# Attention in finer tiles: 32-row score tiles, 32-column value products, a four-bank ring and a new order of stages

**Profiler page.** The page is one execution under the profiler, slowest core; times in us unless marked ns, Lnnn a source line. Parts: engine busy times, 40 slices in busy tenths (PEclk is TensorE's granted clock), DMA queues, the critical chain, the costliest instruction groups (busy, mean ns, idle before and its releaser), DMA issues.

```text
span 696.7 us, 15102 instructions
## 1 busy us (share of the span) xinstructions
PE 572.5 (82%) x4270; PEld 475.2 (68%) x4271; DVE 344.1 (49%) x1014; ACT 290.2 (42%) x704; POOL 166.7 (24%) x304
## 2 busy tenths in 40 slices
PE   3899996898879479768612299999999999999992
PEld 2567674666746346646512289999999999999991
DVE  5457665567437526627524244545444454444531
ACT  2356655764525147335302043343433434344340
POOL 2012113112210521311551302212122121221211
PEclk9799999999879879999865599999999999999997
DMA  9999930000000100400783211221222222122221
GB/s 291 353 334 334 348 127 2 1 1 1 31 2 1 62 0 1 152 0 31 239 266 139 69 32 30 38 38 30 46 30 38 38 31 45 30 38 38 32 30 15
DMA packets 49079, 58.63 MB, mean 84 GB/s; under 512 B 3092, under 2 KB 45588, under 8 KB 48916
## 3 DMA queue, kind: packets, MB, share of 16 engines
q1 hardware_dynamic: 40544, 47.02, 21.4%
q0 software_dynamic: 7152, 9.38, 8.1%
q10 hardware_dynamic: 1348, 1.78, 0.8%
HBM read 28.59 MB, written 29.57 MB: 83 GB/s over the span
## 4 chain that ended last, share of the span: by engine, by line
PE 66%; DVE 10%; issue 7%; POOL 7%; ACT 6%; DMA 2%; ACTq 1%; SPq 0%; POOLq 0%; DVEq 0%
PE ps_w L981 19%; PE ps_s L971 10%; PE ps_p L971 10%; PE ring L830 5%; POOL routed_rows L590 4%; PE ps_w L895 3%; PE ps_o L879 3%; PE ps_s L854 3%; DVE smax L1077 3%; PE ps_p L865 2%; PE ring L913 2%; ACT xn L667 2%; PE ring L903 2%; DVE experts L1103 1%; PE ring L815 1%
## 5 line engine op out<-in xcount | busy, mean ns | idle before, releaser
L981 PE MATMUL ps_w<-experts,probsT 128*128 x624 | 141.2, 379 | 0.8 <-DVE gates L1262 0.8
L981 PEld LDWEIGHTS ps_w<-experts,probsT 128*128 128x128 f32 x624 | 115.5, 190 | 15.3 <-issue 1.2
L616 POOL DMA_INDIRECT out_x<-onorm,slot_tok x39 | 65.8, 1687 | 231.5 <-DVE onorm L1264 231.5
L1243 DVE COPY x<-experts 128x512 f32 x156 | 68.3, 479 | 46.1 <-PE ps_s L971 32.1
L971 PEld LDWEIGHTS ps_s<-oT,x 128*128 128x128 f32 x624 | 77.3, 195 | 4.1 <-ACT probsT L761 1.3
L971 PE MATMUL ps_s<-oT,x 128*128 128x128 f32 x624 | 77.9, 279 | 1.6 <-ACT oT L750 1.6
L971 PE MATMUL ps_p<-oT,x 128*128 128x128 f32 x624 | 76.4, 276 | 0.0
L1077 DVE TENSOR_REDUCE smax<-ps_s 128x8 f32<-128x512 f32 x64 | 43.7, 683 | 66.0 <-PE ps_s L854 65.9
L750 ACT ACTIVATE oT<-ring 128x256 f32<-128x256 f32 x39 | 15.0, 385 | 140.8 <-PE ring L957 140.8
L971 PEld LDWEIGHTS ps_p<-oT,x 128*128 128x128 f32 x624 | 73.2, 193 | 0.0
L568 POOL TENSOR_SCALAR veps<-mv 128x1 f32<-128x1 f32 (+1 forms) x52 | 10.8, 208 | 224.1 <-DVE mv L1048 222.5
(11 more groups left out here) (149 smaller groups left out, 775.4 us busy)
## 6 DMA issues: line engine op xcount, KB each, us to landing
routed_rows<-empty SPq DMA_DIRECT2D x1, 17550.0 KB, 67.2
experts<-in_w SPq DMA_DIRECT2D x16, 1024.0 KB, 12.3
xn<-routed_rows SPq DMA_DIRECT2D x39, 130.0 KB, 2.1
x<-in_x SPq DMA_DIRECT2D x4, 512.0 KB, 10.5
out_x<-x SPq DMA_DIRECT2D x4, 512.0 KB, 3.2
experts<-in_mats SPq DMA_DIRECT2D x3, 512.0 KB, 9.5
b_rows<-in_vecs ACTq DMA_DIRECT2D x1, 1024.0 KB, 8.9
experts<-in_mats SPq DMA_DIRECT2D x1, 768.0 KB, 11.3
```

Source lines behind the costliest of these rows:

```text
L616: pool.indirect_dma_start(out=out, out_offset=bass.IndirectOffsetOnAxis(ap=slot_tok[:, 0:1], axis=0), in_=ysb[:, :], in_offset=None, compu ...
L981: pe.matmul(ps_w[:, 0:D], hidT[:, k, :], experts[:, bass.ds(e * EW + (C * FF + k * D), D)], start=(k == 0), stop=(k == KF - 1)).then_inc(y ...
L1243: dve.tensor_copy(w1s[:, :, at:at + QK * P], frm[:, :, at:at + QK * P]).then_inc(w1_ready, 1)
```

**Starting point.**

- median of 3 runs: 698.34 us
- the profiled execution's own time: 698.45 us
- span in the profile: 696.7 us
- mean granted TensorE clock: 0.918
- TensorE matmuls (PE) busy: 572.5 us (82%)
- VectorE (DVE) busy: 344.1 us (49%)
- ScalarE (ACT) busy: 290.2 us (42%)
- GpSimd (POOL) busy: 166.7 us (24%)

**Reference program.**

```python
# attention, 16 heads of 16 columns; k and v come from ctx (4, 64, 256)
q, k, v = heads(x_normed @ Wq.T + bq), heads(ctx @ Wk.T + bk), heads(ctx @ Wv.T + bv)
scores = einsum('blhe,bshe->bhls', q, k) * tau + delta      # tau, delta per batch / key
a = softmax(scores / 4)
attn = einsum('bhls,bshd->blhd', a, v).reshape(B, L, D) @ Wo.T + bo

x = x + attn_0(layernorm(x))
# layer 0 feed-forward: x_prev is x shifted by one row
x = x + sigmoid(xr @ W_r.T) * (square(relu(xk @ W_k.T)) @ W_v.T)
x = x + attn_1(layernorm(x))
# layer 1 feed-forward: 8 experts of width 1024, top 2 per row
x = x + sum over the two best experts of weight * (gelu(xn @ W1[e] + b1[e]) @ W2[e] + b2[e])
```

**Modification.** The scores of a step are made in four tiles of 32 rows of TensorE, each with a PSUM bank of its own, where there were two tiles of 64 rows. The products of probabilities and values are cut in four quarters of 32 columns, where there were two halves of 64. The banks of the probabilities, the value products and the projection join the ring, which now has four banks. All blocks of layer 0 come before those of layer 1, and every stage has a place given by a table (four places to a step). The two indirect DMAs of a tile are stages of their own, with places behind most of the steps. TensorE runs 40 small matmuls before its first work and 20 before the loop over the slots. Two experts' weights, not three, are loaded early; the row vectors go through DRAM.

```diff
+QUADS = 4
+QUAD = P // QUADS
+QH = QUAD // E
-HALF = P // 2
+COLS_OF_VALUES = P // 4
...
-BLOCKS = [(0, 0), (0, 1), (0, 2), (1, 0), (0, 3), (1, 1), (1, 2), (1, 3)]
+BLOCKS = [(0, 0), (0, 1), (0, 2), (0, 3), (1, 0), (1, 1), (1, 2), (1, 3)]
...
+OWN_NORMS = (27, 14, 20, 24, 34, 31, 34, 38, 44, 50, 49, 56, 58, 63, 72, 72, 110, 87, 85, 92, 93, 94, 98,
+             104, 126, 124, 117, 121, 128, 129, 139, 143)
...
+ROUTE = {0: (122, 125, 118, 123, 129, 140, 142, 144, 145, 163, 154, 159, 154, 159, 156, 155, 151),
+         1: (97, 109, 109, 113, 114, 116, 117, 120, 123, 146, 144, 139, 146, 135, 140, 134, 149),
+         2: (156, 163, 157, 165, 172, 172, 172, 172, 172, 172, 172, 172, 172, 172, 172, 172, 172),
+         3: (139, 149, 146, 146, 150, 152, 153, 161, 163, 170, 163, 163, 170, 170, 170, 170, 168)}
...
+        put(at[7], ("ranks", b), ("choose", b, 3))
+        put(at[8], ("places", b))
+        for j in range(JT):
+            for k in range(2):
+                put(at[9 + 2 * j + k], ("scatter", b, j, k))
...
+    for n in range(LAST + 3):
         if n < LAST:
-            out.extend([("scores", n + 1), ("shift", n + 1)])
-        out.append(("turn_probs", n))
-        if n:
+            out += [("scores", n + 1)] + both("shift", n + 1)
+        out += fill.pop(4 * n, [])
+        if n <= LAST:
+            out += both("probs", n)
+        if 0 < n <= LAST + 1:
             out.append(("turn_out", n - 1))
...
-        EARLY = 3
+        EARLY = 2
...
-        ring = [pb("ring0", 512), pb("ring1", 512)]
-        ps_s = pb("ps_s", 1024)
-        ps_p = pb("ps_p", 1024)
-        ps_o = pb("ps_o", 512)
-        ps_w = pb("ps_w", 512)
+        ps_s = pb("ps_s", QUADS * 512)
+        ring = [pb(f"ring{k}", 512) for k in range(BANKS)]
+        score_banks = ps_s[:, :].rearrange("p (g w) -> p g w", g=QUADS)
...
+            def keep_going(n, bank):
+                for _ in range(n):
+                    pe.matmul(bank[:, 0:P], ones[:, :], ones[:, :], start=True, stop=True)
+            pe.wait_ge(const_ready, 4)
+            keep_going(40, ring[BANKS - 1])
...
+                for g in range(QUADS):
+                    rows = slice(g * QUAD, (g + 1) * QUAD)
+                    if n and g % 2 == 0:
+                        pe.wait_ge(sub_done, 2 * (n - 1) + g // 2 + 1)
+                    pe.matmul(score_banks[:, g, 0:C * QH * S].rearrange("p (h s) -> p h s", s=S), quarter[rows, :],
+                              rows3[rows, DELTA + b * S:DELTA + (b + 1) * S].unsqueeze(1).to_broadcast([QUAD, C * QH, S]),
                               start=True, stop=False)
                 for c in range(C):
-                    for f in range(2):
-                        at = f * 512 + c * GH * S
-                        rows = slice(f * HALF, (f + 1) * HALF)
-                        mm = pe.matmul(ps_s[:, at:at + GH * S], qT[rows, b, c, j * P:(j + 1) * P], heads_in(l, b, c)[rows, :],
-                                       start=False, stop=(c == C - 1))
-                        if c == C - 1:
-                            mm.then_inc(s_done, 1)
+                    for g in range(QUADS):
+                        rows = slice(g * QUAD, (g + 1) * QUAD)
+                        mm = pe.matmul(score_banks[:, g, c * QH * S:(c + 1) * QH * S], qT[rows, b, c, j * P:(j + 1) * P],
+                                       heads_in(l, b, c)[rows, :], start=False, stop=(c == C - 1))
+                mm.then_inc(s_done, 1)
...
-                    for half in (slice(0, HALF), slice(HALF, P)):
-                        mm = pe.matmul(ps_o[half, to * VW:(to + 1) * VW], probsT[:, a, half], vbd[:, (l * B + b) * PAIRS + to, :],
+                    for part in range(0, P, COLS_OF_VALUES):
+                        half = slice(part, part + COLS_OF_VALUES)
+                        mm = pe.matmul(bank[half, to * VW:(to + 1) * VW], probsT[:, a, half], vbd[:, (l * B + b) * PAIRS + to, :],
                                        start=True, stop=True)
...
+            pe.wait_ge(packed_done, B)
+            pe.wait_ge(scattered[BLOCKS[-1][1]], 16 * 2 * JT)
+            keep_going(20, ring[RING["ranks", BLOCKS[-1][1]] % BANKS])
```

More of the change, by code:

```diff
@@ L86, in order_of_stages, with put @@
 def order_of_stages():
-    out = []
+    fill = {}
+    def put(place, *stages):
+        fill.setdefault(place, []).extend(stages)
     def both(stage, *which):
         return [(stage, *which, 0), (stage, *which, 1)]
[L93 to L103, removed]
@@ L106, in order_of_stages @@
[L106 to L110, removed]
     for n in range(LAST + 1):
         l, b, j = block_of(n)
[L115 to L137, removed]
@@ L149, in order_of_stages @@
[L149 to L169, removed]
-        if n < LAST:
-            out.extend([("scores", n + 1), ("shift", n + 1)])
-        out.append(("turn_probs", n))
-        if n:
+        put(OWN_NORMS[n], ("norm", 2 * l + 1, b, j))
@@ new lines, in order_of_stages @@
+    for b, at in OPENING.items():
+        put(at[0], ("stats0", b), ("rstd0", b))
+        for h in range(2):
+            put(at[1 + h], ("norm", 0, b, 2 * h), ("norm", 0, b, 2 * h + 1))
+            put(at[3 + h], ("turn", 0, b, h))
+        put(at[5], ("vals", 0, b))
+        for c in range(C):
+            put(at[6 + c], ("query", 0, b, c))
+    for c in range(C):
+        put(SECOND_KEYS[c], ("keys", 1, c))
+    for b, at in SECOND_VALUES.items():
+        put(at, ("vals", 1, b))
+    for b, at in FEED.items():
+        for h in range(2):
+            put(at[h], ("turn", 1, b, h))
+        for w in range(2):
+            put(at[2 + w], ("before", b, w), ("mix", b, w))
+        for c in range(C):
+            put(at[4 + c], ("key", b, c))
+        put(at[6], ("square", b))
+        for h in range(2):
+            put(at[7 + h], ("gate", b, h))
+        for h in range(2):
+            put(at[9 + 2 * h], ("value", b, h))
+            put(at[10 + 2 * h], ("gated", b, h))
+        for h in range(2):
+            put(at[13 + h], ("norm", 2, b, 2 * h), ("norm", 2, b, 2 * h + 1))
+        for h in range(2):
+            put(at[15 + h], ("turn", 2, b, h))
+        for c in range(C):
+            put(at[17 + c], ("query", 1, b, c))
@@ new lines, in order_of_stages @@
+    for b, at in ROUTE.items():
+        for h in range(2):
+            put(at[2 * h], ("turn", 3, b, h))
+            put(at[2 * h + 1], ("logits", b, h))
+        for part in range(3):
+            put(at[4 + part], ("choose", b, part))
+        put(at[7], ("ranks", b), ("choose", b, 3))
[3 more added lines that the diff above has]
+                put(at[9 + 2 * j + k], ("scatter", b, j, k))
+    b = BLOCKS[0][1]
+    out = [("stats0", b), ("rstd0", b)] + both("keys", 0) + [("norm", 0, b, j) for j in range(JT)]
@@ L178, in order_of_stages @@
-        out.append(("values", n))
-        if n:
-            out.append(("project", n - 1))
[L181 to L185, removed]
+            out += both("exp", n + 1)
@@ L186, in order_of_stages @@
+        out += fill.pop(4 * n + 1, [])
+        if n <= LAST:
+            out.append(("values", n))
+        out += fill.pop(4 * n + 2, [])
+        if 0 < n <= LAST + 1:
+            out.append(("project", n - 1))
+        out += fill.pop(4 * n + 3, [])
+    for place in sorted(fill):
+        out += fill[place]
     return out
@@ L195, with later @@
     NTH[s] = sum(x[0] == s[0] for x in NTH)
-RING_READS = {"keys": B, "vals": 2, "turn": 1, "turn_out": 1, "query": 1, "key": 1, "gate": 1, "value": 2, "logits": 1, "ranks": 1}
+BANKS = 4
+RING_READS = {"keys": B, "vals": 2, "turn": 1, "probs": 1, "values": 1, "turn_out": 1, "project": 1, "query": 1, "key": 1,
+              "gate": 1, "value": 2, "logits": 1, "ranks": 1}
 RING = {s: n for n, s in enumerate(x for x in ORDER if x[0] in RING_READS)}
-RING_FREE = {s: sum(RING_READS[x[0]] for x in RING if RING[x] < n and RING[x] % 2 == n % 2) for s, n in RING.items()}
+RING_FREE = {s: sum(RING_READS[x[0]] for x in RING if RING[x] < n and RING[x] % BANKS == n % BANKS) for s, n in RING.items()}
 for s, n in RING.items():
     if s[0] == "value":
-        assert ORDER.index(("gated",) + s[1:]) < min(ORDER.index(x) for x in RING if RING[x] >= n + 2)
+        assert ORDER.index(("gated",) + s[1:]) < min(ORDER.index(x) for x in RING if RING[x] >= n + BANKS)
+CHOICE = {(part, b): sum(("choose", x, part) in NTH and NTH["choose", x, part] < NTH["choose", b, part] for x in range(B))
+          for part in range(4) for b in range(B)}
+def later(*stages):
+    return max(stages, key=lambda s: RING[s])
 ADDED, MEANS = {}, {}
@@ L364, in build @@
         ring_done = sem("ring_done")
-        ring_read = [sem("ring_read0"), sem("ring_read1")]
+        ring_read = [sem(f"ring_read{k}") for k in range(BANKS)]
         keys_out = sem("keys_out")
@@ L470, in _ @@
             load_x(1)
-            for k in range(2, len(MATS_LOADED) - 1):
+            load_mats(2)
+            sp.wait_ge(pad_ready, 1)
+            sp.wait_ge(ld_split, 16)
```

(122 more changed lines are left out.)

183 lines of the change are left out of this document (76 added, 107 removed), and 3 rows, old and new, of the table FEED.

**Forecast.** TensorE's remaining work in the attention stretch was taken as the bound: 12 + 260 + 30 = 302 us to the last norm, loop from near 340 to near 643 us, less 1 or 2; forecast 642 us, range 616 to 670.

**After the run.** Change in run time: -14.2%.

The changed kernel takes 598.53 us (median of 4 runs, 597.37 to 602.39) against 698.31 us before: ratio 0.8576, 95% interval 0.8535 to 0.8618, some 100 us less. The forecast was 642 us with a range from 616 to 670.

A forecast was written before the change was run, and what follows sets the result against it.

The forecast's parts named there:

- the last norm at 302 us: End of the attention stretch: 12 + 260 of TensorE's work + 30 idle = 302 us, instead of 366.7.
- Value products: Attention stretch: 64 records in quarters cost between nothing and 34 us more than 32 in halves; counted 10 us more.
- Idle time: TensorE in the attention stretch: four-bank ring and finer order close much of 77 us idle; 30 us left.
- the four-bank ring would close idle time: Attention stretch: ring and finer order together should close much of TensorE's 77 us idle time, leaving 30.
- Clock: TensorE in the attention stretch: with fewer gaps the mean clock, 0.90, should rise, worth some 15 us.
- Scores: Attention stretch: four row tiles side by side save 0.4 us a step, 13 us in 32 steps.
- The doubt that the loading of weights might take over: Scores in the attention stretch: half of 0.32 + 0.92 us a step could go, unless weight loading takes over.
- the end of routing: Between last norm and loop: about 28 scatters, 37 us, where it took 26 us; loop starts near 340 us.
- the 304 us read for the loop: Expert loop: 304 us long, hardly touched by the change, ending near 643 us.
- the 1 or 2 us that the 20 small matmuls ahead of it were to give back: Expert loop: the warm matmuls give back 1 or 2 us.
- The way to a slower kernel: Whole kernel: value records keep 33 ns (34 us), idle time stays, scatters add 11 us: 730 us; slower had chance 0.07.

**Why the time fell by 100 us, and why the prediction missed.**

**The main cause is the new order of the stages.** With the old order of blocks and places put back in the changed kernel, and nothing else, it took 678.9 us instead of 598.5: 80 of the 100 us. The smaller tiles, the four-bank ring, the matmuls that keep TensorE going and the changed loads are worth the other 21 us together under the old order. The new order was not run with the old tiles and banks, so the 80 us hold for a kernel that has the new ones. The old order left TensorE idle for 79.7 us up to the last norm, the new one for 18.0. Between 110 and 210 us the new kernel's trace shows no gap on TensorE at all.

**What of the order.** Going from the old order to the new in steps: all scatters behind the other stages, 678.9 to 670.0 us (9 us); the blocks of layer 0 first, to 664.4 (6 us, not clear of the noise); the places of the routing, of the opening (first norms, transposes, queries, values) and of layer 1's keys and values, to 637.7 (27 us); those of the layer 0 feed-forward, to 600.5 (37 us); the norms behind the steps, to 598.5 (nothing measurable). The times 637.7 and 600.5 us are those of the changed kernel with places put back. The steps may share their effects, so the split would look a little different in another sequence. Why one place is better than another inside a group was not taken apart.

**The mechanism.** GpSimd, ScalarE and VectorE work through their stages in the order of one table. In the kernel before, eight scatters of 1.27 us stood on GpSimd ahead of norms for which TensorE then waited 14.4 and 10.5 us. One such norm started on GpSimd at 240.75 us, as the eighth scatter ended, and TensorE's wait ended at 245.9. With only the scatters moved to the end the kernel before took 688.1 instead of 700.6 us, and its longest such waits were 4.6 and 3.3 us. The Trainium skill, "PSUM — Partial Sum Buffer", section "Engine vs sequencer instructions", says that the queues of these three engines are strictly first in, first out. By that rule a norm that is ready still waits for the scatters ahead of it; the trace agrees.

The scatters are only 9 of the 80 us. For the feed-forward's 37 us the waits show a part: with its old places TensorE waited 11.2 us, in four waits, until VectorE had formed the gated products, and with the new places not once. What else made those places and the routing's better is not shown.

**Where the prediction went wrong, step by step.** It put the last norm at 302 us; it came at 252.7. The step that failed is above all the price of the value products. Five terms make up the 49 us, each rounded:

- *Value products, 21 us.* They were counted as 10 us dearer in quarters, because 32 records in two halves had taken 33 ns each, which looked like a price of the instruction. That step failed in sign. Quarters take 0.69 us a step for 64 records, 11 ns each, and halves 1.06 us: 11.8 us of TensorE's work less in 32 steps, and 10.5 us less in the sum over all steps (25.6 against 36.1 us). The 33 ns was no price of an instruction: in four tiles of 32 columns the records, 200 ns each on average, overlap so far that 64 take 0.69 us. The Trainium skill, "TensorEngine Tiling (Array Packing)", section "Key Properties", says that different tiles load weights and multiply in parallel; the trace agrees. The Trainium skill, "TensorEngine Tiling (Array Packing)", section "Instruction Overhead", gives about 60 cycles of overhead for each matmul, by which 64 in a row would take an estimated 1.6 us at 2.4 GHz; the trace shows 0.69 us, and the measurement decides. Putting the halves back alone cost the whole kernel only 5 to 8 us, since part of the work fills idle time.
- *Idle time, 12 us.* 30 of 77 us were left in the sum; 18.0 remained. That the finer order would close most of it was right. That the four-bank ring would close idle time under any order was not: with it and the old order 79.7 us stayed.
- *Clock, 7 us.* The rise with fewer gaps was forecast and sized at 15 us. The same 3652 products ahead of the loop took 255.0 us at a granted clock of 0.86 under the old order and 233.3 us at 0.93 under the new: 21.7 us. Up to the last norm the clock was 0.89, 0.93, 0.94 and 0.98 where TensorE was idle for 79.7, 54.4, 40.3 and 18.0 us. So a gap was paid for twice, once as idle time and again in the products around it.
- *Work that moved, 6 us.* The new order puts 33 routing products behind the last norm that the old order runs ahead of it. Without them the two orders' busy times would differ by 21.7 us and not 27.5. The sum had no term for them.
- *Scores, 4 us.* Forecast at 0.4 us a step, measured 0.52 (from 1.18 to 0.66 us). The doubt that the loading of weights might take over was not borne out.

Against that, the end of routing was forecast at 38 us and took 43. The mechanism was right: 28 scatters followed the last norm and took 35.4 us. Another 7.6 us pass until TensorE starts, mostly until the last scatter has landed and the first slot is loaded. The forecast set out from 26 us before the change, but TensorE's first product of the loop came 28.7 us after the last norm. For the same reason the 304 us read for the loop held 2.4 us of waiting. From its first product the loop took 301.3 us before and 301.2 us after, so the 1 or 2 us that the 20 small matmuls ahead of it were to give back are not seen; they ended 9.3 us before it began.

So the direction was right and one sign was wrong. All five terms that set the last norm erred to the slow side, the value products and the idle time by over 10 us each, so the sum left the range on the fast side. The way to a slower kernel, with every value record at 33 ns and the softmax chain setting the pace, failed in both of its conditions: each value record cost 11 ns, and TensorE was kept busy without a gap for 100 us, so the chain of a step did not bound it there.

**What to carry to other kernels.**

When the busiest engine is idle for a fifth of a stretch, price that idle time twice: what closed it also raised the clock of the work that stayed (21.7 us beside 61.7 us here). Ask first for the order in which the other engines' queues meet their work, because the places of small stages between the steps moved this kernel more than the tiles and buffers together (80 against 21 us, with the new tiles and buffers in place). A cost per record read from two tiles side by side is no floor: run the same work in four before counting records.

**What was not expected of the hardware.**

- 64 float32 value records of 32 columns run in 0.69 us, 11 ns each, where 32 records of 64 columns take 1.06 us, 33 ns each.
- Scatters in a row cost GpSimd 0.96 us and a gap of 0.30 us each, between the steps (from 230.6 us in the kernel before) as behind them; the last of 28 had landed 5.2 us after it was issued, where the last of 8 in the kernel before took 2.4 us.
- The same 3652 matmuls differed by 9% in busy time between two orders of the same kernel (255.0 and 233.3 us, granted clock 0.86 and 0.93).
